# Recommendation tower on eight cores: the late shifted copies of unit 0 by DMA, and a far matmul over 128 rows

## The chip, the cores and the metric

The program runs on all 8 cores of one Trainium2 chip. Each core takes 64 of the 512 samples and runs the same code on its own data. The metric is device microseconds of the slowest core. The engines are TensorE (matmuls, with weight loads listed apart), VectorE, ScalarE, GpSimd and SyncE; in rows of the profile they are PE and PEld, DVE, ACT, POOL and SP. A name with q behind it (SPq, ACTq) is the queue in which that engine issues DMAs.

## The reference

Each sample has 32 embedding rows of 64 numbers, gathered from 32 tables. Two layers cross the rows with one another, position by position; a small perceptron follows.

```python
def _cin_layer(h, h0, W, b):
    Wr = W.reshape(W.shape[0], Hn, Mn)
    x = jnp.einsum('bhd,bmd,ohm->bod', h, h0, Wr) + b[None, :, None]
    return jax.nn.relu(x)
x1 = _cin_layer(h0, h0, W1, b1)
next_hidden = x1[:, :64]
direct1 = x1[:, 64:]
direct2 = _cin_layer(next_hidden, h0, W2, b2)
result = jnp.concatenate([direct1, direct2], axis=1)
z = jnp.sum(result, axis=-1)
h = jnp.concatenate([z, dense_ctx], axis=1)
h = jnp.maximum(h @ W_top1 + b_top1, 0.0)
h = jnp.maximum(h @ W_top2 + b_top2, 0.0)
y = h @ W_top3
```

## The kernel before, in words

A core's 64 samples are cut into 8 units of 8 samples; a unit has 8 x 64 = 512 columns. Each engine has its own hand-written list of instructions, in order, and semaphores tie the lists together. So the order of the work around the change is what is written, engine by engine.

The 32 rows of a unit are spread over 128 partitions: each row four times ("same"), and beside it shifted copies, in which partition 4f + r of copy j holds row f + r + 4j (modulo 32). These are the rolls, j = 0 to 7, in four groups g of two. Products of "same" with rolls 0 to 3 are layer 1's near terms (four tiles, feat1). The terms at a distance of 16 rows are the far tile: 16 pairs, held four times in 64 rows, so that one matmul adds up exact splits of the numbers. The values of an even unit lie in rows 0 to 63 and those of an odd one in rows 64 to 127. layer1 (L721) has four f32 matmuls over 128 rows and the far matmul (L732) over the 64 rows of its unit.

Layer 2 spreads each half of x1 over the partitions (xa) and multiplies it with all eight rolls: 16 tiles, in 8 instructions of VectorE (products2, L419, issued from L431). A few tiles go to TensorE whole in f32 (L745). Most are split: ScalarE rounds them into part (round_part, L570), GpSimd or VectorE subtracts that to get rest (form_rest, L262 and L434), and TensorE makes three fast matmuls of part and rest (L751, L752, L755). Units 0 to 2 have 5 whole tiles and 11 split ones, later units 2 and 14. All rests of units 0 to 2 are GpSimd's; from unit 3 on VectorE makes three per unit. A unit's last rests stand at the end of its layer 2.

For units 1 to 7 "same", the rolls and the sides of the far tile come through DRAM. GpSimd gathers the rows by indirect DMA; SyncE waits for that, stores them twice into a DRAM tensor (store, L292), waits until they have landed, and loads them back in the wanted layouts: load_same (L296), load_roll (L306, one DMA of 256 KB per roll), load_sides (L312). The order of SyncE's list (L341 to L363) is: ids, pick, two weights; store(1), wait, unit 1's same, rolls 0 to 3 and sides; store(2), store(3), unit 2's layer 1 loads with sides of 2 and 3, unit 1's rolls 4 to 7; then unit by unit. It starts with unit 1, because unit 0 takes another way: its gathered rows are masked and split by VectorE, and TensorE picks rows out of them with 0/1 matrices (two matmuls per copy, L768 and L771) straight into PSUM. VectorE multiplies from there, and ScalarE copies the picked rolls to SBUF (copy_roll, L638) for layer 2. Rolls 0 to 3 are picked first (L778 to L788), rolls 4 and 5 after layer 1 (L796), rolls 6 and 7 after the first spread (L806). ScalarE's list (L649 to L678) puts copy_roll(2) and copy_roll(3) between unit 0's first roundings; copy_same(1), which brings unit 1's rows to PSUM, follows them.

VectorE's list for the start (L462 to L503): masks, layer 1's products of unit 0, the split of the far weights and of the far tile, then products2 of unit 0 with products of units 1 and 2 between them. The product products1(2, 0) (L500) stands before products2(0, 7), the last of unit 0. GpSimd's list: gathers of units 0 to 5, the rests of unit 0, the gathers of units 6 and 7, a late piece of the weight split (L287), then the rests of unit 1 and on.

Of the kernel before, what the change touches and what calls it, by code (L numbers as in the profile page):

```python
# [9 lines left out]
F32R = mybir.dt.float32r  # L10
# [4 lines left out]
P = 128  # L15
# [10 lines left out]
T1 = 4  # L26
# [68 lines left out]
PICK_SHIFTED = P  # L95
PICK = P + P + Q * Q * (B_ARR - 1)
MASK, MINUS, BIAS, BT, WT3 = 0, 4, 6, 8, 14
# [6 lines left out]
def build(nc, ids, table, pick, spread, w1ab, w1x, consts, w2, wt1, wt2, ctxT, out):  # L104
# [16 lines left out]
    with ctx:  # L121
        def sb(name, shape, dt=F32):
            return ctx.enter_context(nc.sbuf_tensor(name, shape, dt))

        def sem(name):
            return ctx.enter_context(nc.semaphore(name))
# [20 lines left out]
        w1x_part = sb("w1x_part", [P, P], F32R)  # L147
        w1x_split = sb("w1x_split", [P, P], F32R)
        spread_sb = sb("spread_sb", [P, A_ARR, P])
# [29 lines left out]
        first_far = far_bank[0:XK]  # L179
        last_roll = banks[:, 6:8]  # L180
        top1_ps, top2_ps = banks[:, 4:8, 0:B], banks[:, 0:2, 0:B]
# [4 lines left out]
        s_store = [sem(f"s_store{u}") for u in range(U)]  # L186
        s_zeros, s_pick, s_pick_ready, s_picked, s_spread = sem("s_zeros"), sem("s_pick"), sem("s_pick_ready"), sem("s_picked"), sem("s_spread")
        s_rows_part, s_row_part, s_row_rest, s_rows_rest = sem("s_rows_part"), sem("s_row_part"), sem("s_row_rest"), sem("s_rows_rest")
        s_first_same, s_first_roll = sem("s_first_same"), sem("s_first_roll")
# [44 lines left out]
        def far_feat(unit):  # L234
            return feat_x[far_rows(unit)] if unit == 0 else far_bank[far_rows(unit)]


        def xa_loads(unit):
# [52 lines left out]
        def _(sp):  # L291
            def store(u):  # L292
                sp.wait_ge(s_gather[u], 16 * NG)
                sp.dma_start(store_dst(u), gathered[:, u].unsqueeze(1).to_broadcast([P, 2, NG * D])).then_inc(s_store[u], 16)
# [48 lines left out]
            sp.dma_start(w1ab_sb, w1ab).then_inc(s_w1, 16)  # L343
            sp.dma_start(w1x_sb, w1x).then_inc(s_w1x, 16)
            store(1)
            sp.wait_ge(s_store[1], 16)
# [29 lines left out]
        def _(dve):  # L376
            def split_rows(dst, value, rounded, minus_column):
                return nc.vector.scalar_tensor_tensor(dst, rounded.bitcast(F32), minus_column, value, ALU.mult, ALU.add)

            def rolled(u, g):  # L380
                if u == 0:
                    dve.wait_ge(s_first_roll, g + 1)
                else:
                    dve.wait_ge(s_roll[u % ROLL_SLOTS][g], (u // ROLL_SLOTS + (u % ROLL_SLOTS > 0)) * (16 * GROUP))

# [26 lines left out]
            def split_far(u):  # L412
                held = far_rows(u)
                dve.wait_ge(s_part_x, far(u))
                if u >= 2:
                    dve.wait_ge(s_mult1, mult1(u - 1, FAR))
                split_rows(split_x[held], far_feat(u), part_x[held], minus_sb[held, 1:2]).then_inc(s_split_x, 1)
# [16 lines left out]
            def form_rest(u, q):  # L434
                k = PARTS.index(q)
                dve.wait_ge(s_part, part2(u, q))
                if u >= 1 and q in parts(u - 1):
                    dve.wait_ge(s_mult2, mult2(u - 1, "rest", q))
                nc.vector.tensor_tensor(rest[:, k], feat2[:, q], part[:, k].bitcast(F32),  # L439
                                        ALU.subtract).then_inc(s_rest_dve, 1)  # L440

            def sum_d(z, u, x):
                return nc.vector.tensor_reduce(z[:, u * UB:(u + 1) * UB], x.rearrange("p (b d) -> p b d", d=D), AX.X, ALU.add)
# [17 lines left out]

            nc.vector.memset(zeros[:], 0.0).then_inc(s_zeros, 1)  # L462
            dve.wait_ge(s_pick, 16)
            nc.vector.tensor_copy(pick_sb, pick_raw[:]).then_inc(s_pick_ready, 1)
# [16 lines left out]
            dve.wait_ge(s_w1_ready, 3)  # L481
            split_rows(w1x_split[:], w1x_sum[:], w1x_part[:], minus_sb[:, 0:1]).then_inc(s_w1_ready, 1)
            split_far(0)
# [5 lines left out]
            products2(0, 2)  # L489
            sum1(0)  # L490
            products2(0, 3)
            products2(0, 4)
# [69 lines left out]
        def _(act):  # L562
# [95 lines left out]
            nc.scalar.activation(w2_part[:, NWF - NW:], w2_raw, ACT.Copy).then_inc(s_w2_part, 1)  # L658
            act.wait_ge(s_picked, 5)
            copy_roll(2, first_roll[:, 0:GROUP])  # L660
            round_part(0, ROUNDS[0])
            round_part(0, ROUNDS[1])
            act.wait_ge(s_picked, 6)
            copy_roll(3, last_roll)
            act.wait_ge(s_first_roll, 4)
            copy_same(1)
# [53 lines left out]
        def _(pe):  # L720
            def layer1(u, tiles=MULT1):  # L721
                ps = x1_ps[:, u % SLOTS]
                if u >= SLOTS:
                    pe.wait_ge(s_x1, u - SLOTS + 1)
                if u >= SLOTS + SUMS_DVE:
                    pe.wait_ge(s_z1, u - SLOTS - SUMS_DVE + 1)
                for tile in tiles:
                    start, stop = tile == MULT1[0], tile == MULT1[-1]
                    if tile == FAR:
                        held = slice(u % 2 * XK, (u % 2 + 1) * XK)  # L730
                        pe.wait_ge(s_split_x, far(u))
                        nc.tensor.matmul(ps, w1x_split[held], split_x[held], start=start, stop=stop).then_inc(s_mult1, 1)  # L732
                    else:
                        pe.wait_ge(s_pair1, made1(u, tile // GROUP))
                        nc.tensor.matmul(ps, w1_sb[:, tile], feat1[:, tile], start=start, stop=stop).then_inc(s_mult1, 1)  # L735
# [37 lines left out]
            def shifted(j):  # L773
                return PICK_SHIFTED + Q * Q * j
# [17 lines left out]
            layer1(0, MULT1[:T1])  # L792
            pe.wait_ge(s_w1_ready, 4)
            layer1(0, MULT1[T1:])
            pe.wait_ge(s_first_roll, 1)
            for j in (4, 5):  # L796
                pick_part(first_roll[:, j - 4], shifted(j))
                last = pick_rest(first_roll[:, j - 4], shifted(j))
            last.then_inc(s_picked, 1)
            pe.wait_ge(s_x1, 1)  # L800
            pe.wait_ge(s_spread, 16)
            pe.wait_ge(s_first_roll, 2)
            nc.tensor.matmul(xa_ps[:, 0], spread_sb[:, 0], x1[:, 0], start=True, stop=True).then_inc(s_xa_ps[0], 1)
            pe.wait_ge(s_first_same, 1)
            pe.wait_ge(s_far, 1)
            for k, j in enumerate((6, 7)):  # L806
                pick_part(last_roll[:, k], shifted(j))
                last = pick_rest(last_roll[:, k], shifted(j))
            last.then_inc(s_picked, 1)
            nc.tensor.matmul(xa_ps[:, 1], spread_sb[:, 1], x1[:, 0], start=True, stop=True).then_inc(s_xa_ps[1], 1)  # L810
            pe.wait_ge(s_w2_whole, 16)
            pe.wait_ge(s_first_roll, 3)
            layer2(0, mults2(0)[:1])
            pe.wait_ge(s_w2_rest, 1)
            layer2(0, mults2(0)[1:step_of(0, 4)])
            pe.wait_ge(s_w2_rest, 2)
            layer2(0, mults2(0)[step_of(0, 4):step_of(0, FIRST_TILES)])
            layer1(1)
            layer2(0, mults2(0)[step_of(0, FIRST_TILES):step_of(0, SPREAD_AT)])
# [105 lines left out]
```

## Time and profile before

| what | us |
|---|---|
| runs of the kernel before | 160.95, 158.97, 161.94 |
| their median | 160.95 |
| the profiled execution, its own time | 158.37 |
| its span, first to last instruction on the slowest core (core 0) | 156.6 |
| spans of the eight cores | 155.4 to 156.6 |
| TensorE busy (515 matmuls) | 148.3 (95%) |
| GpSimd busy | 128.4 (82%) |
| VectorE busy | 124.4 (79%) |
| ScalarE busy | 112.4 (72%) |

Times in rows are in us from the start of the span, on core 0 where nothing else is said. The profiled execution is one run; about 1.8 us of its time lie outside the span. TensorE's matmuls are pipelined and their ends modelled, so the chain of waits tells more of their spacing than their durations do.

### The profile page before, as it was taken

The numbers are of one execution on the slowest core, as the hardware profiler recorded it, in microseconds if no ns is written. First come the engines' busy times: TensorE is split into PE (matmuls) and PEld (weight loads), VectorE is DVE, ScalarE is ACT, GpSimd is POOL, SyncE is SP. The second block draws the span as 40 slices with busy tenths as digits, with TensorE's granted clock in tenths as the row PEclk, the third lists the DMA queues.
The fourth block names the chain that finished last, engine by engine and source line by source line (L and its number), as shares of the span: only waits on it lengthen the run. The fifth ranks groups of instructions, "written<-read, shape, count | busy, mean of one in ns | idle before, by whom it ended". The sixth has DMA issues, their size and how long they took to land.

```text
span 156.6 us, 2118 instructions; the slowest of 8 cores (155.4 to 156.6 us)
## 1 busy us (share of the span) xinstructions
PE 148.3 (95%) x515; PEld 94.7 (60%) x515; DVE 124.4 (79%) x129; ACT 112.4 (72%) x321; POOL 128.4 (82%) x105
## 2 busy tenths in 40 slices
PE   6989975979999999999999999999999999999975
PEld 5863632536646754576468655865587558778773
DVE  0079299998999079577999999999979990999751
ACT  3026765663591999399999879998999779999110
POOL 2774789995799799949999999879999999999100
PEclk9999999999999999999999999999999999999996
DMA  3777594898996589999707893899098603000000
GB/s 27 194 168 209 108 290 134 207 252 214 280 256 211 198 131 276 260 309 237 271 3 214 254 280 124 218 243 278 4 212 243 215 2 136 1 4 0 0 0 0
DMA packets 15822, 26.08 MB, mean 167 GB/s; under 512 B 2242, under 2 KB 4418, under 8 KB 15810
## 3 DMA queue, kind: packets, MB, share of 16 engines
q1 hardware_dynamic: 14722, 24.23, 55.5%
q10 hardware_dynamic: 576, 1.19, 3.0%
q0 software_dynamic: 512, 0.53, 2.4%
q8 instruction: 4, 0.07, 0.2%
q14 instruction: 8, 0.07, 0.1%
HBM read 21.87 MB, written 0.92 MB: 146 GB/s over the span
## 4 chain that ended last, share of the span: by engine, by line
PE 76%; DMA 11%; DVE 6%; issue 2%; POOL 2%; SPq 2%; ACT 0%; DVEq 0%
PE banks L755 15%; PE banks L751 15%; PE banks L752 14%; PE banks L735 13%; PE banks L745 13%; DMA roll<-rows 4%; DMA rows<-gathered 4%; DVE feat L431 2%; PE banks L732 2%; POOL gathered L258 2%; DMA gathered<-in_table,idx 2%; DVE feat L399 1%; DMA ids_sb<-in_ids 1%; PE banks L850 1%; SPq L310 1%
## 5 line engine op out<-in xcount | busy, mean ns | idle before, releaser
L267 POOL TENSOR_TENSOR rest<-feat,part 128x512 fp32r<-128x512 f32 x83 | 110.7, 1367 | 7.8 <-ACT part L579 3.8
L431 DVE TENSOR_TENSOR feat<-banks,roll 128x1024 f32<-128x1024 f32 x64 | 75.4, 1212 | 13.2 <-ACT banks L599 9.9
L579 ACT ACTIVATE part<-feat 128x512 fp32r<-128x512 f32 (+1 forms) x64 | 57.2, 913 | 13.2 <-DVE feat L431 5.8
L751 PE MATMUL banks<-part,w_part 128*128 128x512 f32 x103 | 48.4, 470 | 1.9 <-ACT part L579 1.9
L755 PE MATMUL banks<-rest,w_part 128*128 128x512 f32 x103 | 41.2, 429 | 0.0
L752 PE MATMUL banks<-part,w_rest 128*128 128x512 f32 x103 | 40.7, 395 | 0.0
L620 ACT ACTIVATE banks<-banks,consts_sb 128x64 f32<-128x64 f32 x104 | 30.3, 304 | 0.0
L735 PE MATMUL banks<-feat,w_sb 128*128 128x512 f32 x64 | 29.1, 595 | 0.2 <-DVE feat L399 0.2
L751 PEld LDWEIGHTS banks<-part,w_part 128*128 128x128 f32 x103 | 19.4, 188 | 12.1 <-issue 5.0
L745 PE MATMUL banks<-feat,w_whole 128*128 128x512 f32 x50 | 25.7, 596 | 1.0 <-DVE feat L431 1.0
L755 PEld LDWEIGHTS banks<-rest,w_part 128*128 128x128 f32 x103 | 19.2, 188 | 8.8 <-issue 3.4
L752 PEld LDWEIGHTS banks<-part,w_rest 128*128 128x128 f32 x103 | 19.4, 188 | 7.4 <-issue 4.0
L620 ACT ACTIVATION_READ_ACCUMULATOR banks<-banks,consts_sb 128x1 f32 x104 | 23.4, 225 | 0.0
L258 POOL DMA_INDIRECT gathered<-in_table,idx x16 | 16.3, 1021 | 6.7 <-issue 3.4
L735 PEld LDWEIGHTS banks<-feat,w_sb 128*128 128x128 f32 x64 | 12.0, 189 | 13.4 <-issue 12.1
L439 DVE TENSOR_TENSOR rest<-feat,part 128x512 fp32r<-128x512 f32 x20 | 17.6, 890 | 0.0
L399 DVE TENSOR_TENSOR feat<-banks,roll 128x1024 f32<-128x1024 f32 x14 | 17.0, 1212 | 0.0
L745 PEld LDWEIGHTS banks<-feat,w_whole 128*128 128x128 f32 x50 | 9.3, 189 | 6.8 <-issue 5.4
L615 ACT ACTIVATE x<-banks,consts_sb 128x512 f32<-128x512 f32 x8 | 5.5, 690 | 8.9 <-PE banks L732 8.8
L765 PE MATMUL banks<-zeros 128*128 128x256 f32 x20 | 7.4, 555 | 1.2 <-DVE zeros L462 1.2
L599 ACT ACTIVATE banks<-xa 128x512 f32<-128x512 f32 x12 | 7.9, 659 | 0.0
L765 PEld LDWEIGHTS banks<-zeros 128*128 128x128 f32 x20 | 5.7, 293 | 2.5 <-DVE zeros L462 1.2
(58 smaller groups left out, 71.9 us busy)
## 6 DMA issues: line engine op xcount, KB each, us to landing
roll<-rows SPq DMA_DIRECT2D x56, 256.0 KB, 6.3
xa<-x SPq DMA_DIRECT2D x12, 256.0 KB, 2.5
same<-rows SPq DMA_DIRECT2D x7, 256.0 KB, 3.2
x_sides<-rows SPq DMA_DIRECT2D x14, 128.0 KB, 5.8
wt_sb<-in_wt SPq DMA_DIRECT2D x2, 512.0 KB, 8.0
rows<-gathered SPq DMA_DIRECT2D x7, 128.0 KB, 4.6
feat<-in_w ACTq DMA_DIRECT2D x1, 704.0 KB
feat<-in_w1ab SPq DMA_DIRECT2D x1, 512.0 KB
```

The lines of the kernel that those rows point to most:

```text
L258: pool.indirect_dma_start(gathered[:, u, n * D:(n + 1) * D], None, table, bass.IndirectOffsetOnAxis(ap=idx[:, u * NG + n:u * NG + n + 1], ...
L267: nc.gpsimd.tensor_tensor(rest[:, k], feat2[:, q], part[:, k].bitcast(F32), ALU.subtract).then_inc(s_rest_pool, 1)
L399: nc.vector.tensor_tensor(feat1[:, tiles], x.unsqueeze(1).to_broadcast([P, GROUP, N]), shifted, ALU.mult).then_inc(s_pair1, 1)
L431: nc.vector.tensor_tensor(feat2[:, tiles], xa_ps[:, i].unsqueeze(1).to_broadcast([P, GROUP, N]), roll[:, u % ROLL_SLOTS, g * GROUP:(g + 1) ...
L439: nc.vector.tensor_tensor(rest[:, k], feat2[:, q], part[:, k].bitcast(F32), ALU.subtract).then_inc(s_rest_dve, 1)
L579: nc.scalar.activation(part[:, first:last + 1], feat2[:, tiles[0]:tiles[-1] + 1], ACT.Copy).then_inc(s_part, len(tiles))
L620: last = nc.scalar.activation(dst[:, cols], src[:, cols], ACT.Relu, bias=bias, accum_out=z[:, u * UB + b:u * UB + b + 1])
L735: nc.tensor.matmul(ps, w1_sb[:, tile], feat1[:, tile], start=start, stop=stop).then_inc(s_mult1, 1)
L745: nc.tensor.matmul(ps, w2_whole[:, W2_ORDER.index(q)], feat2[:, q], start=start, stop=stop).then_inc(s_mult2, 1)
L751: nc.tensor.matmul(ps, w2_part[:, w], part[:, k], start=start, stop=False)
L752: nc.tensor.matmul(ps, w2_rest[:, w], part[:, k], start=False, stop=stop).then_inc(s_mult2, 1)
L755: nc.tensor.matmul(ps, w2_part[:, w], rest[:, k], start=start, stop=stop).then_inc(s_mult2, 1)
```

## The change

1. SyncE stores unit 0's rows as well, ahead of unit 1's, waits for that to land, and loads rolls 4 to 7 of unit 0 from DRAM (load_layer2(0): four DMAs). Only then comes unit 1's store.
2. TensorE's eight matmuls that picked rolls 4 to 7 go, and ScalarE's copy_roll(2) and copy_roll(3). VectorE's layer 2 products of unit 0 wait for the DMAs for these rolls. The pick matrix becomes narrower.
3. The far matmul of every unit runs over all 128 rows. Its weights have two forms, one for even and one for odd units, with zeros in the half of the rows that the unit does not use. VectorE copies zeros once at the start (three copies) and splits the weights' second half later, after the first sum of unit 0.

```diff
@@ SyncE
             sp.dma_start(w1x_sb, w1x).then_inc(s_w1x, 16)
+            store(0)
+            sp.wait_ge(s_store[0], 16)
+            load_layer2(0)
             store(1)
@@ VectorE
+            def split_w1x(half):
+                held = slice(half * XK, (half + 1) * XK)
+                split_rows(w1x_split[held, half], w1x_sum[held], w1x_part[held], minus_sb[held, 0:1]).then_inc(s_w1_ready, 1)
...
             nc.vector.memset(zeros[:], 0.0).then_inc(s_zeros, 1)
+            dve.wait_ge(s_zeros, 1)
+            nc.vector.tensor_copy(split_x[XK:].rearrange("p (s n) -> p s n", s=2), zeros[XK:].unsqueeze(1).to_broadcast([XK, 2, 2 * P])).then_inc(s_blank, 1)
+            nc.vector.tensor_copy(w1x_split[XK:, 0], zeros[XK:, 0:P]).then_inc(s_blank, 1)
+            nc.vector.tensor_copy(w1x_split[:XK, 1], zeros[:XK, 0:P]).then_inc(s_blank, 1)
...
-            split_rows(w1x_split[:], w1x_sum[:], w1x_part[:], minus_sb[:, 0:1]).then_inc(s_w1_ready, 1)
+            split_w1x(0)
...
             sum1(0)
+            split_w1x(1)
             products2(0, 3)
@@ ScalarE
-            act.wait_ge(s_picked, 5)
-            copy_roll(2, first_roll[:, 0:GROUP])
             round_part(0, ROUNDS[0])
             round_part(0, ROUNDS[1])
-            act.wait_ge(s_picked, 6)
-            copy_roll(3, last_roll)
-            act.wait_ge(s_first_roll, 4)
+            act.wait_ge(s_far, far(0))
             copy_same(1)
@@ TensorE
-                        held = slice(u % 2 * XK, (u % 2 + 1) * XK)
                         pe.wait_ge(s_split_x, far(u))
-                        nc.tensor.matmul(ps, w1x_split[held], split_x[held], start=start, stop=stop).then_inc(s_mult1, 1)
+                        nc.tensor.matmul(ps, w1x_split[:, u % 2], split_x[:], start=start, stop=stop).then_inc(s_mult1, 1)
...
             pe.wait_ge(s_w1_ready, 4)
+            pe.wait_ge(s_blank, 3)
             layer1(0, MULT1[T1:])
-            pe.wait_ge(s_first_roll, 1)
-            for j in (4, 5):
-                pick_part(first_roll[:, j - 4], shifted(j))
-                last = pick_rest(first_roll[:, j - 4], shifted(j))
-            last.then_inc(s_picked, 1)
...
-            for k, j in enumerate((6, 7)):
-                pick_part(last_roll[:, k], shifted(j))
-                last = pick_rest(last_roll[:, k], shifted(j))
-            last.then_inc(s_picked, 1)
             nc.tensor.matmul(xa_ps[:, 1], spread_sb[:, 1], x1[:, 0], start=True, stop=True).then_inc(s_xa_ps[1], 1)
...
+            pe.wait_ge(s_w1_ready, 5)
             layer1(1)
```

## Rows read from the trace of the kernel before

**Rows 1.** Busy by stretch: length; busy PE, PEld, DVE, ACT, POOL (count); clock; DMA share; GB/s.

```profile
9.60:15.60 6.00, 5.81 (x19) 3.05 (x17) 5.14 (x9) 3.16 (x4) 3.26 (x4) 1.00 0.84 224
17.00:25.00 8.00, 6.08 (x20) 3.41 (x19) 6.44 (x6) 6.01 (x8) 6.88 (x6) 1.00 0.92 241
...
75.00:107.00 32.00, 31.97 (x112) 20.50 (x111) 31.30 (x30) 29.21 (x92) 30.61 (x24) 1.00 0.71 202
```

**Rows 2.** Timeline of SyncE's queue: start, issue time, line, DMA, count.

```profile
9.57 0.39 SPq L294 DMA_DIRECT2D rows<-gathered  x1
15.60 0.62 SPq L304 DMA_DIRECT2D same<-rows  x1
...
20.12 1.10 SPq L294 DMA_DIRECT2D rows<-gathered  x2
25.63 0.54 SPq L304 DMA_DIRECT2D same<-rows  x1
26.21 2.54 SPq L310 DMA_DIRECT2D roll<-rows  x4
```

**Rows 3.** Timeline of VectorE: start, duration, operation, [idle before, releaser].

```profile
18.56 1.23 DVE L431 TENSOR_TENSOR feat<-banks,roll 128x1024 f32<-128x1024 f32 x1 [2.78 <-issue]
...
27.38 1.21 DVE L399 TENSOR_TENSOR feat<-banks,roll 128x1024 f32<-128x1024 f32 x1
...
33.66 1.23 DVE L399 TENSOR_TENSOR feat<-banks,roll 128x1024 f32<-128x1024 f32 x1
```

**Rows 4.** Timeline of ScalarE and its queue.

```profile
8.16 0.33 ACTq L646 DMA_DIRECT2D feat<-in_w  x1
...
16.57 0.69 ACT L615 ACTIVATE x<-banks,consts_sb 128x512 f32<-128x512 f32 x1 [1.57 <-PE banks L732]
...
22.45 1.01 ACT L639 ACTIVATE roll<-banks 128x1024 f32<-128x1024 f32 x1
...
36.05 0.63 ACT L579 ACTIVATE part<-feat 128x512 fp32r<-128x512 f32 x1 [1.14 <-DVE feat L431]
...
50.55 0.69 ACT L615 ACTIVATE x<-banks,consts_sb 128x512 f32<-128x512 f32 x1 [3.48 <-PE banks L732]
```

**Rows 5.** Chain of waits around unit 4's far matmul (L732): start, slot.

```profile
79.60 0.23 PE banks L752
79.84 0.42 PE banks L732
80.26 0.43 PE banks L751
```

**Rows 6.** Timeline of TensorE's weight loads (PEld).

```profile
58.53 0.19 PEld L755 LDWEIGHTS banks<-rest,w_part 128*128 128x128 f32 x1 [0.30 <-POOL rest L267]
...
79.77 0.18 PEld L732 LDWEIGHTS banks<-split_x,w1x_split 64*128 64x128 f32 x1 [0.37 <-issue]
...
89.95 0.54 PEld L755 LDWEIGHTS banks<-rest,w_part 128*128 128x128 f32 x3 [0.64 <-DVE rest L439]
```

**Rows 7.** Timeline of TensorE: the first spread of unit 0's x1.

```profile
17.50 1.02 PE L803 MATMUL banks<-x,spread_sb 128*128 128x512 f32 x2
```

**Rows 8.** Timeline of core 2: ScalarE's last weight load, SyncE's first store and load.

```profile
8.08 0.45 ACTq L648 DMA_DIRECT2D w_whole<-in_w  x1
...
12.48 0.39 SPq L294 DMA_DIRECT2D rows<-gathered  x1
...
14.53 0.62 SPq L304 DMA_DIRECT2D same<-rows  x1
```

**Rows 9.** Landing times of unit 2's first two roll loads (26.2 and 26.9).

```profile
DMA to landing us min/median/max: 3.8/4.4/5.1
```

**Rows 10.** Timeline of GpSimd: rests (L267).

```profile
36.76 1.29 POOL L267 TENSOR_TENSOR rest<-feat,part 128x512 fp32r<-128x512 f32 x1 [1.74 <-ACT part L579]
...
43.87 8.73 POOL L267 TENSOR_TENSOR rest<-feat,part 128x512 fp32r<-128x512 f32 x7
53.45 13.70 POOL L267 TENSOR_TENSOR rest<-feat,part 128x512 fp32r<-128x512 f32 x11 [0.85 <-PE banks L752]
```

More of the change, by code:

```diff
@@ L95 @@
 PICK_SHIFTED = P
-PICK = P + P + Q * Q * (B_ARR - 1)
+PICK = P + P + Q * Q * (T1 - 1)
 MASK, MINUS, BIAS, BT, WT3 = 0, 4, 6, 8, 14
@@ L147, in build @@
         w1x_part = sb("w1x_part", [P, P], F32R)
-        w1x_split = sb("w1x_split", [P, P], F32R)
+        w1x_split = sb("w1x_split", [P, 2, P], F32R)
         spread_sb = sb("spread_sb", [P, A_ARR, P])
@@ L179, in build @@
         first_far = far_bank[0:XK]
-        last_roll = banks[:, 6:8]
         top1_ps, top2_ps = banks[:, 4:8, 0:B], banks[:, 0:2, 0:B]
@@ L187, in build @@
         s_zeros, s_pick, s_pick_ready, s_picked, s_spread = sem("s_zeros"), sem("s_pick"), sem("s_pick_ready"), sem("s_picked"), sem("s_spread")
+        s_blank = sem("s_blank")
         s_rows_part, s_row_part, s_row_rest, s_rows_rest = sem("s_rows_part"), sem("s_row_part"), sem("s_row_rest"), sem("s_rows_rest")
@@ L235, in far_feat, with roll_loads @@
             return feat_x[far_rows(unit)] if unit == 0 else far_bank[far_rows(unit)]
+        def roll_loads(unit, g):
+            by_dma = unit % ROLL_SLOTS > 0 or g * GROUP >= T1
+            return unit // ROLL_SLOTS + (1 if by_dma else 0)
         def xa_loads(unit):
@@ L380, in rolled @@
             def rolled(u, g):
-                if u == 0:
+                if u == 0 and g * GROUP < T1:
                     dve.wait_ge(s_first_roll, g + 1)
                 else:
-                    dve.wait_ge(s_roll[u % ROLL_SLOTS][g], (u // ROLL_SLOTS + (u % ROLL_SLOTS > 0)) * (16 * GROUP))
+                    dve.wait_ge(s_roll[u % ROLL_SLOTS][g], roll_loads(u, g) * (16 * GROUP))
             def products1(u, n):
@@ L414, in split_far @@
                 dve.wait_ge(s_part_x, far(u))
-                if u >= 2:
+                if u >= 1:
                     dve.wait_ge(s_mult1, mult1(u - 1, FAR))
@@ L803, in _ @@
             nc.tensor.matmul(xa_ps[:, 0], spread_sb[:, 0], x1[:, 0], start=True, stop=True).then_inc(s_xa_ps[0], 1)
-            pe.wait_ge(s_first_same, 1)
-            pe.wait_ge(s_far, 1)
-            for k, j in enumerate((6, 7)):
-                pick_part(last_roll[:, k], shifted(j))
-                last = pick_rest(last_roll[:, k], shifted(j))
-            last.then_inc(s_picked, 1)
             nc.tensor.matmul(xa_ps[:, 1], spread_sb[:, 1], x1[:, 0], start=True, stop=True).then_inc(s_xa_ps[1], 1)
             pe.wait_ge(s_w2_whole, 16)
-            pe.wait_ge(s_first_roll, 3)
             layer2(0, mults2(0)[:1])
```

## The prediction, made before the change was run

> **What bounds the kernel now.** I read four views in this order. First the busy time by stretch [rows 1]: from 75 to 107 us TensorE is busy in 31.97 of 32 us at full granted clock, and VectorE (31.30) and GpSimd (30.61) are nearly as full. From the middle on the kernel runs at TensorE's pace, with two engines close behind. Second the SyncE queue [rows 2]: all that units 1 and 2 need comes through one in-order queue. The store of unit 1's gathered rows goes out at 9.57 and has landed at 15.60 (6.0 us), and only then come unit 1's loads; the store of unit 2 goes out at 20.12 and its first load follows at 25.63 (5.5 us). Third the start on VectorE and ScalarE [rows 3, 4]: VectorE waits 2.78 us until 18.56; its rows at 27.38 and 33.66 show no idle time before them, while ScalarE waits for it (36.05). So the start-up is VectorE's. Fourth the chain of waits and TensorE's weight loads [rows 5, 6]: TensorE follows itself, broken by short waits at the ends of units: one for GpSimd (58.53) and two for a rest made by VectorE (the one at 89.95 stands for both, the other is at 105.80).
>
> **Removed: picks and copies.** Eight pick matmuls leave TensorE and two copies of 1.01 us leave ScalarE (one is the 22.45 of rows 4). What do they hold up? Unit 0's x1 is ready at 16.57 + 0.69 = 17.26 [rows 4] and its spread starts at 17.50 [rows 7]: at most 0.24 us to gain. The copies stand ahead of ScalarE work that waits for VectorE's chain. So the removal is worth between 0 and -0.24, and I take 0, because a later wait (below) swallows it. The added copies of zeros on VectorE come long before 18.56, in idle time. The second half of the weight split stands in VectorE's start-up chain, a small operation beside products of 1.2 us; the same later wait swallows it, as it moves the chain by less than that wait.
>
> **Added and moved: SyncE's queue.** Ahead of unit 1's store now stand unit 0's store, the wait until it has landed, and four roll loads (2.54 us of issue for four, rows 2). Bounds for what this costs, first by the data: four rolls of 0.262 MB and a store of 0.131 MB are 1.18 MB more ahead of unit 1's store; at the 241 GB/s of 17 to 25 us [rows 1] that is 4.9 us. From 9.6 to 15.6 the DMA engines were 84% busy [rows 1], so 1.0 us of it fits into idle time: 3.9. Then by the waits: on core 2 the last weight load goes out at 8.08 and unit 1's store only at 12.48, and it has landed at 14.53 [rows 8]; on core 0 the store of 9.57 needed until 15.60. Stores seem to land there when the weights before them are through, and 2.05 us is the shortest. Unit 0's store, issued at about 8.2 beside the first weight load [rows 4], may land between 10.3 and, with the 6.0 of rows 2, 14.2. The rolls then leave until 12.8 to 16.7, with data still queued in both cases. I take 4.5 us of delay for unit 1's store, and the same for what SyncE sends after it for unit 2.
>
> A rule of the Trainium skill bears on this ("DMA: Bandwidth & Descriptors", section "Queues, rings and completion order"): each DMA engine takes packets from its queues in turn. By it unit 0's store and rolls would not stand behind ScalarE's weights, and rival B gains. The trace speaks against a quick passage: core 0's store of 9.57 landed only after 6.0 us.
>
> **What is late next.** In unit 2 the second roll goes out 0.64 us after 26.21 and lands 5.1 us later [rows 2, 9], at 31.95: 6.35 after that unit's first load (25.63). For unit 1 the same distance gives 15.60 + 6.35 = 21.95, delayed 26.45, and VectorE uses it at 27.38 [rows 3]: covered. Unit 2 is not: its rolls land at 31.95 and are used at 33.66, a slack of 1.7. Delayed, they land at 36.45, so that product moves by 2.8. Behind it in VectorE's queue stands unit 0's last product, on which the rounding of 36.05 waits [rows 4], on that GpSimd's last rest of unit 0 at 36.76 [rows 10], and behind that in GpSimd's queue stand four gathers and the late weight split. Its first rest of unit 1, at 43.87, becomes 46.67. From there GpSimd makes seven rests without a gap, idles 0.85 before the eighth (53.45 [rows 10]), and TensorE waits for its last rest of that unit at 58.53 [rows 6]: the slack is that 0.85 and no more. ScalarE is in step again by then, since its 50.55 waited 3.48 us for TensorE [rows 4]. So TensorE ends unit 1 late by 2.8 - 0.85 = 1.95 us, and that stays on the path.
>
> **The far matmul.** Over 64 rows its slot is 0.42 and the next matmul's 0.43, where the neighbour ahead over 128 rows takes 0.23 [rows 5]. If all took 0.23, a unit would save 0.19 + 0.20 = 0.39 us. Bounds: nothing, and 0.39. I take 0.39, because the long slots stand only around the 64-row tile while all stream 512 columns. Those of units 0 to 2 lie ahead of the wait at the end of unit 1 and buy nothing; units 3 to 7 buy 5 x 0.39 = 1.95.
>
> Another rule speaks against that ("TensorE: Matmul & The Clock Gate", section "LDWEIGHTS (loading the stationary operand)"): loading weights takes its time by columns, not by rows, so that a half-empty array would be no slower. By it nothing is gained, which is rival C. The trace agrees as to the load itself (0.18 us for 64 rows, 0.19 for 128, rows 6), but not as to the slots of rows 5.
>
> **VectorE's waits.** At 89.95 TensorE's weight load idled 0.64 us for VectorE's rest, against 0.37 ahead of a plain far load [rows 6]: some 0.3 us each, two times. With TensorE 1.95 later and VectorE not, both go: -0.6. Without that lateness they would grow, as VectorE is full to 31.30 of 32.
>
> **The sum.** 1.95 - 1.95 - 0.6 = -0.6 us. Against the profiled execution, 158.37, that is 157.8. The runs of the kernel before (158.97 to 161.94, median 160.95) lie above their profile, by 2.6 in the median; carried to the median the forecast is 160.4. A change under 2% (3.2 us) is about what a measurement of this kernel can't tell from none.
>
> **The rivals.**
> B, the delay is hidden. If unit 1's store is only 2.5 us late, because unit 0's store and rolls slip between the weights, unit 2's product moves by 0.8, GpSimd's 0.85 covers that, and nothing is late. TensorE is then ahead of VectorE, which in units 3 and 4 has only 32 - 31.30 = 0.7 us to give [rows 1]; units 6 and 7 give 0.78 more, and unit 3's matmul up to 0.8 with what precedes it: -1.5 to -2.3, so 158.7 to 159.5. For it: the DMA engines' idle sixth. Against it: the 1.18 MB.
> C, the far slots stay long: 1.95 - 0.6 = +1.35, so 162.3. For it: the ends of matmuls are modelled in the profile, and the slots with them. Against it: the slots are alike in every unit that the chain shows.
> D, slower: unit 0's store lands only when the weights are through, at 15.6 + 0.5 for its own data. Four issues later (2.54) unit 1's store goes out at 18.65 behind four rolls and takes the 5.5 of unit 2's: 24.2, a delay of 8.6. Then the product moves by 6.9, TensorE by 6.05, and the sum is 6.05 - 1.95 - 0.6 = +3.5: 164.4. It decides from a landing of unit 0's store after about 14.5. For it: the 6.0 us of core 0's store. Against it: that store left after the weights, this one leaves beside them.
> That the picks and copies bought nothing is no rival but part of the forecast.
>
> **How the numbers follow.** Forecast 0.52, B 0.20, C 0.12, D 0.12, others 0.04. The forecast's own range, for a delay of 3.9 to 4.9, is 159.8 to 160.8. The range takes in B down to 158.7 and C up to 162.3, with some 0.6 more on either side, as the runs shown lie up to 2 us from their median: 158.0 to 162.9. D is left out. Faster by over 2% (under 157.7): a part of B, 0.12. Slower (over 164.2): most of D, 0.10. Within: 0.78.
>
> **What would show it.** Right: unit 1's store issued at 13 to 17 and landed at 19.5 to 20.6; VectorE idle some 2.5 us ahead of its first product of unit 2; GpSimd's first rest of unit 1 at about 46.7; a wait of TensorE for GpSimd of about 2 us at 58 to 61; the far slot and its follower at 0.23; no wait for VectorE at the ends of units 3 and 4. Wrong: no wait of VectorE for unit 2's rolls (then B), a far slot still at 0.42 (then C), or unit 0's store landing after 14.5 (then D).

## The result, and the profile after

The changed kernel took 163.02 us in the median of 6 runs, the kernel before 159.22 (158.97 to 161.94) in the 6 runs that stand beside it: a ratio of 1.0184 with an interval of 1.0122 to 1.0246. The forecast was 0.6 us faster. The profiled execution took 161.82, its slowest core, core 7, 160.0, against 158.37 and 156.6 before. In two of the changed kernel's runs (175.81 and 178.08) and in experiments 1 to 14, 16 and 17 TensorE was granted less than its full clock, on the whole chip or on a part of it: the ratio above leaves those two out (the other four took 161.82 to 163.57), and in those experiments a ratio stands only where an interval is given, while the others are compared by the start-up or by the half that kept most of its clock.

I look first at where the time is lost. The table has the start of each unit's far matmul, as a mean over the eight cores of one profiled execution each.

| | far 1 | far 3 | far 7 | span |
|---|---|---|---|---|
| before | 33.2 | 63.2 | 126.5 | 156.1 |
| after | 35.8 | 66.8 | 128.6 | 158.6 |
| difference | +2.6 | +3.6 | +2.1 | +2.5 |

Unit 3's far matmul stands right behind the end of unit 1's layer 2. So 2.6 us are gone before unit 1's far matmul, another 1.0 by the end of unit 1, 1.5 come back in the four units from far 3 to far 7, and 0.4 goes again at the end. The slowest core lies further from the mean than before (1.4 against 0.5 us), which makes +2.5 into +3.4.

SyncE's queue after, core 7, as the timeline has it (start, issue time, line, DMA, count), against [rows 2, 8]:

```profile
8.16 0.39 SPq L298 DMA_DIRECT2D rows<-gathered  x1
14.31 2.50 SPq L314 DMA_DIRECT2D roll<-rows  x4
16.86 0.58 SPq L298 DMA_DIRECT2D rows<-gathered  x1
22.04 0.51 SPq L308 DMA_DIRECT2D same<-rows  x1
...
25.12 1.21 SPq L321 DMA_DIRECT2D x_sides<-rows  x2
26.37 1.08 SPq L298 DMA_DIRECT2D rows<-gathered  x2
32.24 0.54 SPq L308 DMA_DIRECT2D same<-rows  x1
32.83 2.48 SPq L314 DMA_DIRECT2D roll<-rows  x4
```

The next row starts when the wait ahead of it ends: unit 0's store took 6.15 us to land, four issues 2.5, unit 1's store 5.2. Over the eight cores unit 1's first load goes out at 21.5 in place of 15.5: 6.0 late (5.1 to 7.7). Unit 2's goes out at 31.2 in place of 25.7, 5.4 late.

VectorE after, core 7 (start, duration, operation, idle before), against [rows 3]:

```profile
25.00 0.75 DVE L385 SCALAR_TENSOR_TENSOR w1x_split<-w1x_part,consts_sb,w1x_sum 64x128 fp32r<-64x128 f32 x1
...
29.60 1.22 DVE L406 TENSOR_TENSOR feat<-banks,roll 128x1024 f32<-128x1024 f32 x1 [1.47 <-issue]
...
39.28 1.23 DVE L406 TENSOR_TENSOR feat<-banks,roll 128x1024 f32<-128x1024 f32 x1 [3.41 <-issue]
```

ScalarE, the same core, against [rows 4]:

```profile
25.47 0.60 ACT L610 ACTIVATE banks<-same 128x512 f32<-128x512 f32 x1 [3.15 <-DMA same<-rows]
...
31.96 0.60 ACT L604 ACTIVATE banks<-x_sides 64x512 f32<-64x512 f32 x1 [3.15 <-DMA x_sides<-rows]
...
41.67 0.63 ACT L595 ACTIVATE part<-feat 128x512 fp32r<-128x512 f32 x1 [4.27 <-DVE feat L438]
```

GpSimd, the same core, against [rows 10]:

```profile
42.38 1.28 POOL L271 TENSOR_TENSOR rest<-feat,part 128x512 fp32r<-128x512 f32 x1 [4.34 <-ACT part L595]
...
49.40 16.19 POOL L271 TENSOR_TENSOR rest<-feat,part 128x512 fp32r<-128x512 f32 x13
```

Read down these three: ScalarE waits for unit 1's same rows and again for its sides, which go out last; VectorE waits 3.41 for unit 2's rolls, the second of which landed at 39.20; ScalarE's rounding waits for VectorE, GpSimd's last rest of unit 0 for ScalarE, and its rests of unit 1 start at 49.40 (mean over the cores 47.8, before 43.3).

TensorE's weight loads at the ends of units, core 7, against [rows 6]:

```profile
60.70 0.19 PEld L766 LDWEIGHTS banks<-rest,w_part 128*128 128x128 f32 x1 [0.63 <-POOL rest L271]
61.94 0.19 PEld L766 LDWEIGHTS banks<-rest,w_part 128*128 128x128 f32 x1 [1.05 <-POOL rest L271]
63.18 0.19 PEld L766 LDWEIGHTS banks<-rest,w_part 128*128 128x128 f32 x1 [1.05 <-POOL rest L271]
93.40 0.65 PEld L766 LDWEIGHTS banks<-rest,w_part 128*128 128x128 f32 x3 [0.24 <-DVE rest L446]
...
109.19 0.53 PEld L766 LDWEIGHTS banks<-rest,w_part 128*128 128x128 f32 x3 [0.86 <-DVE rest L446]
```

At the end of unit 1 TensorE now waits for GpSimd, on core 7 three rests in a row. The wait for VectorE at the end of unit 3 is gone, the one at the end of unit 4 is not. The chain of waits around a far matmul (L743, start and slot), against [rows 5]:

```profile
83.84 0.24 PE banks L763
84.08 0.23 PE banks L743
84.31 0.23 PE banks L762
```

The far matmul and its follower take 0.23 each.

Core 7 is one kind of core. On cores 0, 2, 3 and 6 something else happened first. VectorE on core 3 after:

```profile
20.04 1.22 DVE L438 TENSOR_TENSOR feat<-banks,roll 128x1024 f32<-128x1024 f32 x1
21.18 5.00 DVE L462 TENSOR_TENSOR w_rest<-feat,w_part 128x1024 fp32r<-128x1024 f32 x1
```

and GpSimd beside it:

```profile
21.36 3.73 POOL L271 TENSOR_TENSOR rest<-feat,part 128x512 fp32r<-128x512 f32 x3
```

On the same core before, VectorE and GpSimd:

```profile
20.90 1.60 DVE L451 TENSOR_TENSOR w_rest<-feat,w_part 128x1024 fp32r<-128x1024 f32 x1
```

```profile
20.13 1.28 POOL L267 TENSOR_TENSOR rest<-feat,part 128x512 fp32r<-128x512 f32 x1
```

This instruction splits the second weights (it forms the rest of 8 of their tiles); it takes 1.2 us by itself (core 0 after). Before, GpSimd's first rest began ahead of it, one rest alone, and the split waited for what was left of it: 1.6. After, the first rest began 0.18 us behind it and two more followed without a gap; the split came out 1.09 us after the third. Cores 2 and 6 show the same (5.19, 5.14); on core 0 the second half of the far weight's split was caught, 4.19 in place of 0.35. The Trainium skill ("SBUF — State Buffer", section "Who interferes with whom") says that a VectorE instruction with two inputs in SBUF and a GpSimd instruction that reads SBUF can't run together, and that one of them waits in full. By the same section whoever issues first goes ahead. The trace agrees as to the wait, but not as to who waits: VectorE's recorded start is 0.18 us ahead, and it came out behind three instructions of GpSimd.

What TensorE makes of it, core 3 after, busy time by stretch (columns as in [rows 1], PEclk third from the end):

```profile
24.00:26.00 2.00, 0.00 (x0) 0.00 (x0) 2.00 (x1) 0.60 (x1) 1.09 (x1) 1.00 0.84 153
26.00:28.00 2.00, 0.54 (x1) 0.36 (x2) 1.97 (x4) 0.63 (x1) 0.00 (x0) 0.90 1.00 347
28.00:30.00 2.00, 2.00 (x4) 1.01 (x3) 1.97 (x3) 0.36 (x1) 1.37 (x1) 0.50 1.05 295
```

It idles 3.80 us for VectorE's products, and from 28 to 30 it is busy throughout at half the clock (1.2 in place of 2.4 GHz). Between 24 and 40 us six of eight cores fall to half the clock after, one before.

### The profile page after: what moved, and what is told of

It is laid out like the page before. It is cut to its first block, busy times and chain, and to the rows that moved or that the text cites. A ratio compares the mean times of both kernels' runs of the same rounds, so it can differ in the third digit from the quotient of the medians.

```text
span 160.0 us, 2110 instructions; the slowest of 8 cores (157.1 to 160.0 us)
## 1 busy us (share of the span) xinstructions
PE 146.9 (92%) x507; PEld 94.2 (59%) x507; DVE 125.9 (79%) x133; ACT 110.7 (69%) x319; POOL 128.5 (80%) x105
## 4 chain that ended last, share of the span: by engine, by line
PE 63%; DMA 18%; SPq 5%; POOL 3%; ACT 3%; issue 3%; DVE 2%; DVEq 0%
PE banks L746 13%; PE banks L762 13%; PE banks L766 12%; PE banks L763 12%; DMA rows<-gathered 11%; PE banks L756 10%; DMA roll<-rows 4%; SPq L314 4%; POOL rest L271 2%; DMA gathered<-in_table,idx 2%; ACT part L595 2%; DMA ids_sb<-in_ids 1%; PE banks L851 1%; ACT banks L636 1%; PE banks L743 1%
## 5 line engine op out<-in xcount | busy, mean ns | idle before, releaser
L763 PE MATMUL banks<-part,w_rest 128*128 128x512 f32 x103 | 41.3, 401 | 0.0
L762 PEld LDWEIGHTS banks<-part,w_part 128*128 128x128 f32 x103 | 19.6, 190 | 14.2 <-ACT part L595 7.2
L756 PE MATMUL banks<-feat,w_whole 128*128 128x512 f32 x50 | 25.7, 595 | 1.5 <-DVE feat L438 1.5
```

Source lines behind the costliest of these rows:

```text
L756: nc.tensor.matmul(ps, w2_whole[:, W2_ORDER.index(q)], feat2[:, q], start=start, stop=stop).then_inc(s_mult2, 1)
L762: nc.tensor.matmul(ps, w2_part[:, w], part[:, k], start=start, stop=False)
L763: nc.tensor.matmul(ps, w2_rest[:, w], part[:, k], start=False, stop=stop).then_inc(s_mult2, 1)
```

## The experiments

Theory 1: the late rolls' store, wait and loads on SyncE's queue hold back units 1 and 2. The rivals were that the far matmul gives nothing, that more data slows everything, and later that the going of the picks is what costs.

**1 and 2, each part alone; 5, 12 and 16, the first of them again.** The far part alone, put into the kernel before (with the zeros and the second half of the weight split as in the change), and the changed kernel with that part undone:

```diff
-nc.tensor.matmul(ps, w1x_split[held], split_x[held], start=start, stop=stop)
+nc.tensor.matmul(ps, w1x_split[:, u % 2], split_x[:], start=start, stop=stop)
```

> The kernel before with the far matmul over 128 rows alone (zero halves, weights in two forms); picks, copies and SyncE's list as before. Theory 1 (the long slots come from the 64-row tile): every far matmul and its follower at 0.23 us, 0.39 saved in each of units 2 to 7, of which VectorE gives back part in units 3 and 4: 1.5 to 2.3 us faster than before. Theory 2 (the slots are an artefact, the change gains nothing there): slots may read 0.23, but the time is that of before within 0.5 us.

> The changed kernel with the far matmul back on 64 rows: the late rolls by DMA alone. Theory 1 (the loss comes from SyncE's list, the far matmul gives 2 us back): 4.5 to 5.5 us slower than before, far slots at 0.42. Theory 2 (far matmul worth nothing): about 3 us slower, as the changed kernel is.

> The kernel before with the far matmul over 128 rows alone, once more, since the first time the granted clock was near 0.88 in every kernel, the one before among them. Where the clock is granted in full: theory 1 (the long slots come from the 64-row tile), 1.5 to 2.3 us faster than before; theory 2 (worth nothing), the time of before within 0.5 us.

> The kernel before with the far matmul over 128 rows alone, on the same chip. Both theories: 0.98 to 0.99 of the kernel before (the second look gave 0.986).

> The kernel before with the far matmul over 128 rows alone, for the comparison on the same chip: 0.98 to 0.99 of the kernel before by both theories.

Experiment 1 gave 173.02 against 171.79, without a ratio. Experiment 2, the rolls alone, gave 1.0164 (0.9894 to 1.0434), which decides nothing, but its chain of waits brings the long slots back (at a clock below full, where their neighbours have 0.26 to 0.27):

```profile
87.15 0.48 PE banks L734
87.62 0.48 PE banks L753
```

Experiment 5 gave 0.9857 (0.9769 to 0.9944): the far part alone is a gain, so the loss lies in the rolls part (loads put in, picks and copies taken out).

**3 and 7, gathers earlier; 4 and 8, a product earlier.** Both shorten the chain behind unit 2's late rolls: the gathers of units 6 and 7 ahead of GpSimd's last rest of unit 0, or unit 0's last product ahead of the product that waits.

```diff
+                    if t == 0 and q == rests_pool(0)[-1]:
+                        for u in range(GATHERED_FIRST, U):
+                            for n in range(NG):
+                                gather(u, n)
                     form_rest(t, q)
```

```diff
-            products1(EARLY, 0)
             products2(0, 7)
+            products1(EARLY, 0)
```

> The changed kernel, with GpSimd's four gathers for units 6 and 7 ahead of its last rest of unit 0 instead of behind it. Theory 1 (the delay reaches TensorE through GpSimd's queue, behind that rest): the gathers fall into GpSimd's wait of 2 to 4 us ahead of that rest, its first rest of unit 1 starts 2.5 to 4 us earlier, TensorE's wait for the last rest of unit 1 goes, 1 to 2 us faster than the changed kernel. Theory 3 (1 MB more of DMA traffic and a lower granted clock stretch everything): no change over 0.3 us.

> The changed kernel, with VectorE's last product of unit 0 ahead of the first product of unit 2, so that it does not stand behind the wait for unit 2's rolls. Theory 1 (that wait holds up the last rounding of unit 0, and so GpSimd): the last rest of unit 0 starts 3 to 5 us earlier, no wait of TensorE for GpSimd at the end of unit 1, 1.5 to 3 us faster than the changed kernel; what is left of the loss is unit 1's far tile, late by some 3 us. Theory 3: no change over 0.3 us.

> The changed kernel with GpSimd's four gathers for units 6 and 7 ahead of its last rest of unit 0, once more at a full clock. Theory 1: first rest of unit 1 some 3 us earlier, 1 to 2 us faster than the changed kernel, 1 to 2 us slower than before. Theory 3: no change over 0.3 us against the changed kernel.

> The changed kernel with VectorE's last product of unit 0 ahead of the first product of unit 2, once more at a full clock. Theory 1: the last rest of unit 0 starts 3 to 5 us earlier, no wait of TensorE for GpSimd at the end of unit 1, 1.5 to 3 us faster than the changed kernel, 0 to 1.5 us slower than before; what is left is unit 1's far tile, late by some 3 us. Theory 3: no change over 0.3 us against the changed kernel.

The first time neither had a ratio (174.82 and 174.31 beside 171.79). Again on another chip: 1.0111 (1.0065 to 1.0157) and 1.0103 (1.0046 to 1.0161), still slower than before; the intervals overlap with that of the changed kernel's 1.0184, which was not run on that chip, so a gain over it is not shown. GpSimd's first rest of unit 1 did come some 3 us earlier, as expected (44.7 and 45.0 in the mean, 47.8 in the changed kernel), and the loss didn't go with it. GpSimd's queue is a part of the chain, not the whole.

**6, unit 1's store ahead of the wait.**

```diff
             store(0)
+            store(1)
             sp.wait_ge(s_store[0], 16)
             load_layer2(0)
-            store(1)
```

> The changed kernel, with unit 1's store issued straight behind unit 0's, ahead of the wait for unit 0's landing and the four roll loads. Theory 1 (unit 1's store standing behind that wait and those loads is the loss): unit 1's first load goes out at about 17 instead of 21 to 22, unit 2's store and loads 3 to 4 us earlier; 2 to 4 us faster than the changed kernel, so 0 to 2 us faster than before. Theory 3 (1 MB more of DMA traffic is the loss, wherever it stands): the time of the changed kernel within 1 us.

The ratio was 1.0113 (1.0062 to 1.0165); the expected time, 0 to 2 us under the kernel before, did not come. Unit 1's first load did go out at 17.0 (mean over the cores; 21.5 in the changed kernel), but on core 0 its four roll loads took 3.94 us to issue and the sides followed only at 21.43, and unit 2's first load went out at 29.8 (mean), against 31.2. So it is not only the wait on SyncE. The late rolls' data stands ahead of the others too, which the move leaves as it is; that this is what remains is argued, not tried by itself.

**9 to 12, two by two.** Late rolls by picks or not, their loads on SyncE or not, all with the wide far matmul. In 9 (and 17) the loads are out and nothing takes their place: the products of unit 0 that need rolls 4 to 7 take rolls 0 to 3, so unit 0's numbers are others. In 11 they are in, although the picks still make the rolls:

```diff
-            store(0)
-            sp.wait_ge(s_store[0], 16)
-            load_layer2(0)
             store(1)
...
-                i, g = divmod(p, GROUPS)
+                from_g = g % 2 if u == 0 else g
```

```diff
+            store(0)
+            sp.wait_ge(s_store[0], 16)
+            for j in range(T1, B_ARR):
+                sp.dma_start(roll[:, 2, j], roll_src(0, j)).then_inc(s_spare, 16)
             store(1)
```

> The changed kernel without the store, the wait and the four loads that bring the late rolls of unit 0: the products of unit 0 that need rolls 4 to 7 take rolls 0 to 3 in their place, so the numbers of unit 0 are others, and the work of every engine is the changed kernel's. Theory 1 (SyncE's queue: the store, the wait and the four loads hold back the loads of units 1 and 2): the loads of unit 1 are issued at about 15.6 us as before, the far matmul of unit 3 starts no later than before, and the time is 0.975 to 0.99 of the kernel before, 3 to 4% below the changed kernel. Theory 2 (what costs is that the picks and copies are gone: TensorE falls idle near 20 to 30 us, its clock falls, and VectorE's splits meet GpSimd's rests): as slow as the changed kernel, 1.01 to 1.02 of the kernel before.

> The changed kernel itself, on the same chip as the three others. Both theories: 1.01 to 1.025 of the kernel before, and some of its eight cores show a split on VectorE of 4 to 5.4 us between 20 and 28 us, beside rests of GpSimd.

> The kernel before with the far matmul over 128 rows, which still makes the late rolls with picks and copies, and which also issues the store of unit 0, the wait and the four loads ahead of unit 1's store; they land in a part of the roll buffer that nobody reads before unit 2 fills it. Theory 1: 1.01 to 1.025 of the kernel before, as slow as the changed kernel although nothing of TensorE, ScalarE or VectorE has changed against the same kernel without these loads. Theory 2: as that kernel, 0.98 to 0.99.

> The changed kernel without the loads of the late rolls (unit 0's products take rolls 0 to 3 in their place), again. Theory 1: 0.975 to 0.99 of the kernel before. Theory 2 (the picks' going costs): 1.005 to 1.02.

From 8 to 24 us the clock was full (1.00; 0.98 on one core in experiment 16). The first two columns are means over the eight cores of a profile. The last column is the mean span of cores 4 to 7 over 8 runs (before: 11), whose clock was 0.96 to 0.97 on average in all of them.

| | unit 1's first load | GpSimd's first rest of unit 1 | span, cores 4 to 7 |
|---|---|---|---|
| before, far on 64 rows | 15.5 (its own profile) | 43.3 | 159.2 |
| picks, no loads (12; 16) | 15.7; 15.3 | 44.4; 44.6 | 158.0; 157.7 |
| no picks, no loads (9; 17) | 15.4; 15.5 | 44.0; 44.1 | 157.4; 157.7 |
| no picks, loads (10) | 21.0 | 46.8 | 158.7 |
| picks and loads (11) | 21.6 | 48.0 | 159.7 |

GpSimd's first rest of unit 1 on core 4, in experiment 9 and in experiment 11:

```profile
43.84 6.22 POOL L271 TENSOR_TENSOR rest<-feat,part 128x512 fp32r<-128x512 f32 x5
```

```profile
46.45 3.75 POOL L268 TENSOR_TENSOR rest<-feat,part 128x512 fp32r<-128x512 f32 x3
```

Where there are two runs of a kernel I take their mean. The loads cost 2.8 to 3.5 us at that place and 1.1 to 1.8 at the end, with picks and without; the picks' going costs nothing there (157.4 and 157.7 against 158.0 and 157.7). The runs scatter so that a mean in the last column is uncertain by 0.2 to 0.4. Cores 0 to 3, at a clock below 0.9, order these four kinds alike as to the loads: 169.5 in 10 and in 11 with the loads, 167.5 to 168.5 in the four without; there the picks' going cost 0.7 without the loads, no more than the scatter, and nothing with them. The rival falls as the cause of the loss.

The last column doesn't show the whole loss, though. The changed kernel (10) ends no later there than the kernel before (158.7 against 159.2), while at full clock it ended 2.5 later in the mean: the kernel before took 156.1 at full clock and lost 3 us on this chip, the changed kernel next to nothing (158.6 and 158.7). So what the loads cost at the end at full clock is not measured by it; the start-up columns stand. The expected ratios could not be read: on the whole chip, cores 0 to 3 decided (medians 172.56, 173.70, 173.25, 169.73 for 9 to 12 beside 168.87). Nor did 10 show the long splits that both theories expected: none of its cores had one, and its rests of unit 1 were late all the same.

**13 and 14, the second half of the far weight's split moved up.** It stands in VectorE's chain at 25.00 (0.75 us beside GpSimd); VectorE is idle for 2.55 us just behind unit 0's far split.

```diff
             split_far(0)
+            split_w1x(1)
             products2(0, 0)
...
             sum1(0)
-            split_w1x(1)
```

> The kernel before with the far matmul over 128 rows, with the second half of the far weight's split moved up on VectorE, from behind sum 1 of unit 0 (where TensorE waits for VectorE's products) to right behind the split of unit 0's far features, where VectorE stands idle for 2.55 us. Theory 1 (loads, and beside them this split in a chain that TensorE waits for): no split of 0.75 us or more between 23 and 28 us, TensorE's granted clock falls to half on fewer of the cores between 24 and 34 us, the far matmul of unit 1 0.5 to 1 us sooner than with the split in its old place, the time 0.3 to 0.8% below that kernel. Theory 2 (the place of the split is nothing, as was predicted): the same time within 0.2%.

> The changed kernel with the same move of the split. Theory 1: the far matmul of unit 1 0.5 to 1 us sooner, but unit 2's loads as late as in the changed kernel, so the far matmul of unit 3 and the end no more than 0.5 us sooner: 1.01 to 1.02 of the kernel before. If the split were what cost the changed kernel its time, it would come to 0.985 to 0.995.

VectorE on core 4 with the split in its old place (12) and the new one (13):

```profile
24.39 0.78 DVE L379 SCALAR_TENSOR_TENSOR w1x_split<-w1x_part,consts_sb,w1x_sum 64x128 fp32r<-64x128 f32 x1
```

```profile
15.49 0.35 DVE L379 SCALAR_TENSOR_TENSOR w1x_split<-w1x_part,consts_sb,w1x_sum 64x128 fp32r<-64x128 f32 x1
```

and the busy time by stretch, again 12 and 13:

```profile
26.00:28.00 2.00, 0.37 (x2) 0.33 (x3) 2.00 (x3) 1.47 (x2) 0.66 (x2) 1.00 0.10 19
28.00:30.00 2.00, 2.00 (x7) 1.56 (x6) 2.00 (x3) 0.91 (x3) 2.00 (x2) 0.59 0.81 246
```

```profile
26.00:28.00 2.00, 1.52 (x7) 1.25 (x8) 2.00 (x3) 1.66 (x3) 1.54 (x3) 1.00 0.55 139
28.00:30.00 2.00, 2.00 (x6) 0.70 (x5) 1.97 (x3) 1.06 (x1) 2.00 (x2) 1.00 0.97 223
```

In 12 TensorE is busy for 0.37 of the 2 us from 26, and its clock falls; in 13 it isn't kept waiting, and the clock stays. In the six profiles with the split in its old place and no late loads (1, 5, 9, 12, 16, 17) 25 of 48 cores fall to half the clock between 24 and 40 us; with the early split (13, 18) 2 of 16. On cores 4 to 7 experiment 13 took 156.7, 1.0 and 1.3 us below 16 and 12, on cores 0 to 3 some 2 below. How much of that is the split's own time and how much the clock was not separated. In the changed kernel the same move brought nothing on cores 4 to 7: 158.7 in 14 as in 10.

**15 and 18, all moves together, and the best without the loads.** 15 is the changed kernel with the four moves of 3, 4, 6 and 14; 18 is the kernel of 13.

> The changed kernel with four moves at once: unit 1's store right behind unit 0's on SyncE, the second half of the far weight's split in VectorE's idle stretch, products 7 of unit 0 ahead of the first products of unit 2 on VectorE, and the gathers of units 6 and 7 ahead of GpSimd's last rest of unit 0. Each gave little alone. Theory 1 (the loads of units 1 and 2 are late because two stores, two waits and eight more transfers stand on one queue): still slower than the kernel before with the far matmul over 128 rows and the early split, by 1 to 2.5 us; 0.99 to 1.01 of the kernel before. Rival: the moves add up and it comes to 0.98 or below, as fast as that kernel.

> The kernel before with the far matmul over 128 rows and the early split, again, beside the run above on the same chip: 0.975 to 0.985 of the kernel before where the clock is granted in full, less of a gain where it is throttled. The rival to theory 1 (the split's place is worth nothing) would have it at the 0.986 of the kernel without that move.

On a chip with its full clock 15 took 160.07 and 18 took 157.78, beside 159.15 before: ratios of 1.006 (1.0028 to 1.0092) and 0.9923 (0.9894 to 0.9951). 18 is faster than the kernel before, though by less than the 0.975 to 0.985 expected, and no kernel without the early split was run beside it, so its ratio says nothing of the split's place. 15 is slower than the kernel before. In 15 GpSimd starts unit 1's rests at 43.9 in the mean (before 43.3), so the chain behind the loads is mended for the most part; unit 1's far matmul still starts at 34.7 in the mean, against 33.1 in 18. The data of 15 are those of the changed kernel, only the order differs: this, and the table of far matmuls, in which the changed kernel gains from far 3 to far 7, speak against the rival that more data slows everything. But three cores (1, 2, 7) show a split of 5.0 to 5.4 us, and they and core 0 are the four whose clock stays at half longest and that end last (157.6 to 158.5; the others 155.5 to 156.8).

Splits of over 2.6 us were found on 30 of 88 cores in the eleven profiles with the late loads on SyncE, and on 2 of 72 in the nine without. Why they come with the loads was not tried, and 10 and 14 have the loads without them. GpSimd's gathers wait for earlier gathers to land, which may set when its rests begin. What is seen in all twenty profiles is that the split of the second weights was long (5.0 to 5.4) on just those twenty cores on which GpSimd's first rest started 0.18 to 0.58 us behind it; the other twelve are splits of the far weight.

## Why the prediction was wrong, step by step

**Picks and copies, 0 us: right, as far as can be read.** On cores 4 to 7, 9 and 17 ended 0.3 us ahead of 12 and 16, about the uncertainty of these means; on cores 0 to 3, at their lower clock, they ended 0.7 behind, within the scatter too.

**SyncE's delay, 4.5 us: too small, and this is the term that failed.** Unit 1's loads were 6.0 late and unit 2's 5.4. I worked it from the data, 3.9 to 4.9. Unit 0's store, put between 10.3 and 14.2, was through at 13.8 in the mean (12.4 to 15.1), and unit 1's at 21.5 where I had 19.5 to 20.6.

**"Unit 1: covered": wrong, by 2 us at that place.** I carried only the second roll to its use. Unit 1's sides go out behind the rolls (25.12 on core 7) and held ScalarE until 31.96, and the same rows held it until 25.47. On cores 1, 4, 5 and 7, without a long split, the far matmul of unit 1 came 2.0 us late in the mean. The other four lost 3.2 there, to a stall of VectorE that I had not thought of. Neither is a further loss by the end of unit 1, but for two cores: at unit 3's far matmul the four with the stall were 2.9 late, the others 4.3, and they ended no later. By then the next chain decides. On six cores GpSimd made its rests of unit 1 without a pause, and TensorE's last matmul of that unit started 1.3 us behind the start of GpSimd's last rest, as before the change; only on cores 2 and 6, two of those with the stall, did GpSimd still idle 0.47 for TensorE, so there the stall counted.

**Unit 2's chain through VectorE, ScalarE and GpSimd: the mechanism right, the size off with the delay.** On the four cores without a long split each wait stands where it was put. The second roll of unit 2 landed at 37.4 in place of 31.9 (means over the cores), and the slack ahead of the product that takes it was 1.3 in the mean, where I had core 0's 1.7. GpSimd's first rest of unit 1 came 4.5 late, not 2.8; less the 0.85 of slack that is 3.65, and TensorE was 3.6 late at unit 3's far matmul, where I had 1.95.

**The far slots: right.** 0.23 and 0.23; 4 x 0.39 = 1.56, and the four units from far 3 to far 7 gave 1.5 back. Rival C is out.

**VectorE's waits, -0.6: wrong in half.** The first stood on cores 0, 4 and 7 alone (0.47 to 0.64) and is left on core 0; the second grew on all eight, from 0.65 to between 0.83 and 0.87.

**The second half of the weight split, swallowed by the later wait: right for the changed kernel (14 as 10, on cores 4 to 7), wrong where no wait follows** (13 against 12 and 16).

So +3.6 - 1.5 + 0.4 = +2.5 in the mean and +3.4 in the slowest core, where I had -0.6. Rival D comes out near that with +3.5, but not by its own steps: it needed a landing after 14.5 (three cores) and a delay of 8.6. Rival B's quick passage did not happen on any core: unit 0's store took 5.1 to 6.9 us beside the weights, 5.9 in the mean. The Trainium skill's rule of packets taken in turn ("DMA: Bandwidth & Descriptors", section "Queues, rings and completion order") had spoken for it.

## What to carry to other kernels

When a store, its wait and its loads go into an in-order queue, carry every transfer behind them to its use, the last of the list first, and price the wait by the slowest landing seen: here 6 us, to save engine work whose going was worth some 0.3 us. Take the slack, too, from all the cores and not from one. Look for work of the change's own that stands in a chain another engine waits for: moving 0.75 us of it away was worth 1.0 to 1.3 us. And a mean delay is not the slowest core's.

## What was not expected of the hardware

A VectorE instruction of 1.2 us took 5.0 to 5.4 when GpSimd began a run of three rests 0.2 to 0.6 us behind its start, and 1.6 to 2.4 when GpSimd had begun first and VectorE got in after that one rest.

On the two cores shown TensorE's clock fell to half right after a stretch in which it was nearly idle (0.37 of 2 us; 3.80 us without work). Falls to half between 24 and 40 us came on 25 of 48 cores with the far weight's split in VectorE's chain and no late loads, on 2 of 16 with that split moved, and on 1 of 8 before.

On the half whose clock was held down, the wide far matmul alone gave nothing: cores 0 to 3 took 167.6 and 167.5 us in the mean (12, 16) against 166.2 before, with a mean granted clock of 0.88 against 0.91; on the other half the same kernels were 1.2 to 1.6 us faster than before. With the split moved up (13) the slow half took 165.4 at 0.89. Whether the wide far matmul or the missing waits lowered that clock was not tried.
